# A graph network on one core: 4 KB of a partition for GpSimd's transfer descriptors instead of the default

## The chip, the core and the metric

One of the cores of a Trainium2 chip runs the whole kernel. The metric is the device time of one execution in microseconds, as the median of several runs. TensorE (PE) multiplies matrices, VectorE (DVE) and ScalarE (ACT) work on elements, GpSimd (POOL) issues the gathers of this kernel, SyncE (SP) issues plain transfers. The engines run their own instruction streams and wait for one another through semaphores.

## The reference

There are 12,500 nodes with 32 features and 200,000 edges sorted by destination. Two residual blocks follow one another. The first is an equivariant message layer: a small network of the edge weight makes radial factors, they are multiplied with the direction of the edge and the features of the source node, and the messages are summed at the destination. The second is three graph convolutions, each of which gathers the rows of the source nodes, scales them and sums them at the destination:

```python
h = jnp.maximum(_layernorm(x, axis=-1), 0.0)
x = x + _L0_gnn_ref(h, edge_weight, edge_attr_3, edge_index, L0_gnn_w1, L0_gnn_b1, L0_gnn_w2, L0_gnn_b2)
h = jnp.maximum(_layernorm(x, axis=-1), 0.0)
x = x + _L1_gnn_ref(h, edge_index, L1_gnn_W1, L1_gnn_b1, L1_gnn_W2, L1_gnn_b2, L1_gnn_W3, L1_gnn_b3)
...
def _gcn_conv(x, src, dst, norm, W, b, n_nodes):
    h = x @ W
    msg = h[src] * norm[:, None]
    out = jax.ops.segment_sum(msg, dst, num_segments=n_nodes)
    return out + b
```

What matters here is `Fj = features[src]` in the first layer and `h[src]` in the convolutions: rows of a table are fetched by an index for each edge.

## The kernel before

Four stages run one after another: the message layer (stage 0) and three convolutions (stages 1 to 3). Each writes a table of node rows to HBM and then fetches rows of it by the sources of the edges. A group is 1024 edges, held as 8 tiles of 128 (`TPG = 8`). For a group, SP loads 1024 indices into `idx`, and POOL issues eight indirect transfers in line 768, each of which fetches 128 rows of the table, one for each partition, into one tile of `rows`. Stage 0 gathers all 196 groups in this way; the convolutions gather 92, 100 and 64 groups (`GATHERED`), and take the remaining edges from tables on the core by TensorE, so that they need no transfer. That is 452 groups of 8, or 3616 gathers.

`rows` and `idx` have four slots (`UNROLL = 4`). POOL runs ahead of the consumers by that many groups: at the start of a stage it issues 32 gathers without waiting for a consumer, and from then on it waits, before the first gather of a group, until the slot of four groups ago has been read. In stage 0 the reader is ACT, which copies the gathered rows out in lines 864 to 871 (`rows_copied`); in the convolutions it is TensorE, which sums the rows against a one-hot matrix in line 2137 (`group_summed`). Each gather increases the slot's semaphore `gathered`, for which ACT in stage 0 and PE in the convolutions wait before they read the slot. Between gathers of one group POOL has no wait written in the code:

```python
for j in range(TPG):
    col = j % 2 * KS + j // 2
    (pool.indirect_dma_start(rows_3[:, r, j, :] if n in (1, 3) else rows[:, r, j, 0:WIDTH[n]], None, tables[n],
                             bass.IndirectOffsetOnAxis(ap=idx[:, r, col:col + 1], axis=0))
         .then_inc(gathered[r], 16))
```

A gathered row has 32 float values in stage 0, 96 half-precision values in stages 1 and 3, and 128 float values in stage 2. All other transfers are issued by SP and ACT. The descriptors of POOL's gathers (what to move from where to where) are written by GpSimd into a scratch that the program sets aside in the core's memory when it is built, in line 2257. The kernel's tiles are allocated one after another by name; none of its sizes, loops or orders is computed from what memory is left.

## Time and profile before

| | |
|---|---|
| median of three runs | 8061.44 us (8028.29 to 8071.3) |
| span of the profiled execution | 8083.0 us; no other time of that execution is recorded |
| TensorE busy | 5256.2 us, 65% of the span, at a mean granted clock of 0.721 |
| VectorE busy | 3618.0 us, 45% |
| GpSimd busy | 3513.2 us, 43%, of which 3486.8 us are the 3616 gathers |
| ScalarE busy | 2730.5 us, 34% |
| mean traffic of the transfer engines | 50 GB/s |

The profiled execution's span is 0.27% above the median of the three runs, within what the runs show among themselves (0.53% from the fastest to the slowest). A gather's record on POOL covers the time that GpSimd works on it; the rows land later, and the traffic rows of the transfer queues show when. The queue of POOL's gathers is q0. "Issue" is time in which an engine waits for nothing that the profile shows.

The stages lie at about 34 to 3110 us (stage 0, after the preparation with which its first gathers overlap), 3168 to 4700 us (stage 1), 4778 to 6810 us (stage 2) and 6888 to 8045 us (stage 3).

### The profile page before, as it was taken

What the parts mean: (1) busy time and instruction counts of PE and PEld (TensorE: products, weight loads), DVE (VectorE), ACT (ScalarE), POOL (GpSimd) and SP (SyncE); (2) the same over time, 40 slices, a digit from 0 to 9 for tenths busy, and PEclk for the clock granted to TensorE, in tenths of its full rate; (3) what the DMA queues carried; (4) which work ended last, traced back from release to release, by engine and by line L of the source; (5) the groups of instructions that cost most, each with busy time, mean ns of one, the idle gap of its engine ahead of it and who ended that gap; (6) DMA issues with size and microseconds to landing.
All of it is one profiled execution on the core that took longest, in us unless ns stands there. A gap on an engine that the chain in (4) does not pass through costs nothing.

```text
span 8083.0 us, 169450 instructions
## 1 busy us (share of the span) xinstructions
PE 5256.2 (65%) x62463; PEld 3511.6 (43%) x62464; DVE 3618.0 (45%) x8469; ACT 2730.5 (34%) x6550; POOL 3513.2 (43%) x3660
## 2 busy tenths in 40 slices
PE   4777677776767775554544557777777778455555
PEld 2444344443434443333333345555555556333333
DVE  6666566665656656444444442222222223333334
ACT  3333333333333333444444432222222223222222
POOL 5545445444444542444444434333333332444442
PEclk8877788787877776555555567887777788565566
DMA  2111111111111113222222221111111112222223
GB/s 66 26 26 27 24 26 27 26 26 24 27 24 26 26 25 37 59 55 55 55 55 55 55 80 55 57 56 53 56 55 53 55 55 83 68 79 81 78 82 87
DMA packets 494908, 400.37 MB, mean 50 GB/s; under 512 B 269575, under 2 KB 454828, under 8 KB 493537
## 3 DMA queue, kind: packets, MB, share of 16 engines
q10 hardware_dynamic: 146996, 207.67, 7.6%
q0 software_dynamic: 115712, 109.02, 7.1%
q1 hardware_dynamic: 231536, 74.48, 4.2%
q8 instruction: 459, 7.52, 0.4%
q14 instruction: 205, 1.68, 0.1%
HBM read 375.52 MB, written 15.29 MB: 48 GB/s over the span
## 4 chain that ended last, share of the span: by engine, by line
PE 38%; another core or an unknown queue 22%; DVE 18%; issue 17%; ACT 2%; DVEq 1%; DMA 1%; ACTq 0%; SPq 0%
PE radial L2051 14%; PE sums L1926 5%; DVE scratch L1344 4%; DVE scratch L1336 4%; PE sums L2137 4%; PE psX L2066 3%; PE psT L2066 3%; PE radial L1911 2%; PE psX L2069 2%; DVE scratch L1354 2%; PE psT L2069 1%; DVE shared L1310 1%; PE radial L2033 1%; PE radial L1908 1%
## 5 line engine op out<-in xcount | busy, mean ns | idle before, releaser
L768 POOL DMA_INDIRECT rows<-table,idx x3616 | 3486.8, 964 | 4415.6 <-PE sums L2137 2099.7
L2051 PE MATMUL radial<-arena,shared 128*32 128x96 bf16 (+1 forms) x31200 | 1469.7, 283 | 1072.6 <-issue 907.8
L2051 PEld LDWEIGHTS radial<-arena,shared 128*32 128x32 bf16 (+1 forms) x31200 | 848.1, 120 | 1551.6 <-issue 1311.4
L1926 PE MATMUL sums<-scratch,onehot 128*64 128x264 f32 (+1 forms) x9408 | 1134.5, 393 | 378.2 <-DVE scratch L1361 207.2
L1926 PEld LDWEIGHTS sums<-scratch,onehot 128*64 128x64 f32 x9408 | 818.2, 161 | 924.6 <-issue 480.7
L834 ACT ACTIVATE dist<-iota,rel 128x64 f32<-128x64 f32 (+1 forms) x2368 | 619.5, 342 | 1190.4 <-PE sums L1926 790.0
L1597 DVE TENSOR_SCALAR shared<-scratch,line 128x640 bf16<-128x640 bf16 (+1 forms) x906 | 408.3, 451 | 1367.9 <-remote 1102.7
L991 ACT CAST scratch<-radial 128x480 bf16<-128x480 f32 x860 | 470.8, 556 | 1593.4 <-remote 985.1
L1911 PE MATMUL radial<-shared 64*128 64x384 f32 x3136 | 880.9, 583 | 81.4 <-issue 77.8
L1336 DVE TENSOR_TENSOR scratch<-radial,shared 128x512 f32<-128x512 f32 x784 | 536.4, 684 | 740.4 <-remote 704.1
L1344 DVE TENSOR_TENSOR scratch<-radial,shared 128x768 f32<-128x768 f32 x784 | 741.6, 946 | 0.0
L987 ACT COPY scratch<-radial 128x384 f32<-128x384 f32 x350 | 167.3, 478 | 1275.4 <-remote 824.9
L1908 PE MATMUL radial<-shared 64*128 64x384 bf16 x1568 | 304.2, 370 | 403.2 <-DVE scratch L1344 239.6
L1626 DVE TENSOR_TENSOR shared<-radial,shared 128x480 bf16<-128x480 bf16 x860 | 345.0, 402 | 354.3 <-remote 231.3
L857 ACT ACTIVATE shared<-shared,b1c,w1c 128x512 f32<-128x512 f32 x196 | 256.9, 1311 | 657.1 <-remote 642.3
L1911 PEld LDWEIGHTS radial<-shared 64*128 64x128 f32 x3136 | 371.7, 222 | 206.1 <-issue 203.5
L1623 DVE TENSOR_TENSOR shared<-iota,shared 128x480 f32<-128x480 f32 x350 | 230.1, 657 | 394.9 <-remote 182.3
L2069 PE MATMUL psT<-shared,scratch 128*96 128x96 bf16 x2150 | 252.7, 271 | 203.0 <-issue 107.9
L2069 PE MATMUL psX<-shared,scratch 128*96 128x96 bf16 x2150 | 242.8, 264 | 187.3 <-issue 107.7
L1908 PEld LDWEIGHTS radial<-shared 64*128 64x128 bf16 x1568 | 81.9, 96 | 648.3 <-issue 321.1
L2137 PE MATMUL sums<-onehot,rows 128*128 128x80 f32 (+1 forms) x2844 | 346.5, 286 | 25.9 <-issue 24.9
L2137 PEld LDWEIGHTS sums<-onehot,rows 128*128 128x128 f32 (+1 forms) x2844 | 310.3, 196 | 77.3 <-issue 65.6
(236 smaller groups left out, 5445.4 us busy)
## 6 DMA issues: line engine op xcount, KB each, us to landing
scratch<-places_d ACTq DMA_DIRECT2D x242, 800.0 KB
rows<-table,idx POOLq DMA_INDIRECT x3616
shared<-in_edge_weight SPq DMA_DIRECT2D x390, 128.0 KB
idx<-in_src SPq DMA_DIRECT2D x451, 4.0 KB
table<-arena SPq DMA_DIRECT2D x24, 256.0 KB, 2.7
table<-arena SPq DMA_DIRECT2D x2, 1176.0 KB, 10.6
accT<-in_edge_attr SPq DMA_DIRECT2D x2, 1152.0 KB
table<-arena SPq DMA_DIRECT2D x24, 96.0 KB, 2.0
```

Source lines behind the costliest of these rows:

```text
L768: (pool.indirect_dma_start(rows_3[:, r, j, :] if n in (1, 3) else rows[:, r, j, 0:WIDTH[n]], None, tables[n], bass.IndirectOffsetOnAxis(ap ...
L834: ins = nc.scalar.activation(dist[:, j, 0:span], iota[:, 0:span], ACT.Abs, scale=-1.0, bias=rel[:, bass.ds(step.tile(u) + j, 1)])
L991: nc.scalar.copy(taken[n][:, h, :, :], radial[0][:, h, 0:KC * F3].rearrange("p (t f) -> p t f", f=F3)).then_inc(bucket_copied, 1)
L1336: prod = v.tensor_tensor(msg[:, h, t:t + 2, 0:2 * SEG0].rearrange("p t (m s) -> p t m s", s=16), R[:, :, 0:256].rearrange("p t (m s) -> p ...
L1344: last = v.tensor_tensor(msg[:, h, t:t + 2, SEG0 + 16 * (MUL + 1):TAIL0].rearrange("p t (n s) -> p t n s", s=16), R[:, :, 256:384].unsquee ...
L1908: nc.tensor.matmul(radial[q % 2][:, k, 0:RDIM], ones_h[half, :], bias_rows[half, :], start=True, stop=False, tile_position=(k * HID0, 0))
L1911: last = nc.tensor.matmul(radial[q % 2][:, k, 0:RDIM], hid[half, u % 2, q, :], w2n[half, 0, :], start=False, stop=True, tile_position=(k * ...
L1926: last = nc.tensor.matmul(there, onehot[:, u % 2, 4 * h + t, 0:SW], taken_from, start=(h + q + part == 0), stop=(h == 1 and q == 1 and par ...
L2051: last = nc.tensor.matmul(d, from_src[n][:, h, i, t, :], table_of(n, s), start=True, stop=True, tile_position=(0, 32 * i))
L2066: last = nc.tensor.matmul((psX if v % 2 else psT)[0:BWIN, 0:HID], to_dst[n][:, h, t, :], taken[n][:, h, t, :], start=(c + t == 0), stop=(c ...
L2069: last = nc.tensor.matmul((psX if v % 2 else psT)[0:w, 0:BWIN], taken[n][:, h, t, :], to_dst[n][:, h, t, :], start=(c + t == 0), stop=(c * ...
L2137: mm = nc.tensor.matmul(sums[0:w, u % 2, 0:CWIN], far_rows[j], (onehot if n == 2 else onehot_3)[0:counts[j], u % 2, j, 0:CWIN], start=(j = ...
```

## The change

The program is built with a scratch of 4096 bytes of each partition for GpSimd's transfer descriptors, where before it took the default. Nothing else is edited. The built program has the same instructions in the same order on all five engines.

```diff
-    nc = bacc.Bacc("TRN2", target_bir_lowering=False, num_devices=1)
+    nc = bacc.Bacc("TRN2", target_bir_lowering=False, num_devices=1, dynamic_dma_scratch_size=4096)
```

## Rows read from the trace of the kernel before

**Rows 1.** The page: busy time by engine, then the last chain by engine
```profile
PE 5256.2 (65%) x62463; PEld 3511.6 (43%) x62464; DVE 3618.0 (45%) x8469; ACT 2730.5 (34%) x6550; POOL 3513.2 (43%) x3660
...
PE 38%; another core or an unknown queue 22%; DVE 18%; issue 17%; ACT 2%; DVEq 1%; DMA 1%; ACTq 0%; SPq 0%
```

**Rows 2.** The page's groups: the gathers, and the sums that read them (busy, mean | idle)
```profile
L768 POOL DMA_INDIRECT rows<-table,idx x3616 | 3486.8, 964 | 4415.6 <-PE sums L2137 2099.7
...
L2137 PE MATMUL sums<-onehot,rows 128*128 128x80 f32 (+1 forms) x2844 | 346.5, 286 | 25.9 <-issue 24.9
```

**Rows 3.** POOL's waits: 77 to 3110 us (stage 0)
```profile
POOL rows L768 <- ACT shared L871: 1040.6, 166, 20.3
POOL rows L768 <- issue: 453.7, 1373, 2.0
```

**Rows 4.** POOL's waits: 3229 to 4700, 4860 to 6810, 6900 to 8045 us
```profile
POOL rows L768 <- PE sums L2137: 604.2, 88, 22.2
...
POOL rows L768 <- PE sums L2137: 974.1, 94, 14.7
...
POOL rows L768 <- PE sums L2137: 499.6, 59, 12.7
```

**Rows 5.** All waits, whole run: the three largest that a transfer ends
```profile
POOL rows L768 <- DMA table<-arena: 109.4, 1, 109.4
...
POOL rows L768 <- DMA idx<-in_src: 28.8, 1, 28.8
...
ACT shared L969 <- DMA scratch<-places_d: 22.3, 16, 10.3
```

**Rows 6.** Timeline of POOL in stage 0: start, length, idle before it
```profile
1990.83 0.94 POOL L768 DMA_INDIRECT rows<-table,idx  x1 [5.05 <-ACT shared L871]
1992.08 0.95 POOL L768 DMA_INDIRECT rows<-table,idx  x1 [0.30 <-issue]
...
1999.81 0.94 POOL L768 DMA_INDIRECT rows<-table,idx  x1 [0.30 <-issue]
2006.41 0.94 POOL L768 DMA_INDIRECT rows<-table,idx  x1 [5.66 <-ACT shared L871]
```

**Rows 7.** Instructions of the tile rows: duration ns min/median/max, first and last start
```profile
L768 POOL DMA_INDIRECT rows<-table,idx x3616: 938/944/3341, 34.7 to 8022.5; - x191
...
L864 ACT COPY shared<-rows x196: 434/453/461, 76.1 to 3098.3; 128x192 f32<-128x192 f32 x196
...
L1310 DVE TENSOR_TENSOR shared<-arena,rows x196: 739/751/816, 77.8 to 3103.7; 128x576 f32<-128x576 f32 x196
```

**Rows 8.** Transfer traffic, 2000.8 to 2005.8 us, in 40 slices of 0.125 us
```profile
DMA  0000033000000000000000000000000000245445
...
q0 software_dynamic: 32, 0.02, 1.9%
```

**Rows 9.** Transfer traffic, 7060 to 7070 us, in 40 slices of 0.25 us
```profile
DMA  9999999996340003300024000330000610000002
```

**Rows 10.** Timeline of POOL at the start of stage 1
```profile
3168.58 0.94 POOL L768 DMA_INDIRECT rows<-table,idx  x1 [109.39 <-DMA table<-arena]
3169.83 0.94 POOL L768 DMA_INDIRECT rows<-table,idx  x1 [0.30 <-issue]
...
3207.83 0.94 POOL L768 DMA_INDIRECT rows<-table,idx  x1 [0.30 <-issue]
3230.93 0.94 POOL L768 DMA_INDIRECT rows<-table,idx  x1 [22.15 <-PE sums L2137]
```

**Rows 11.** The page's transfer queues: packets, MB, share of 16 engines
```profile
q0 software_dynamic: 115712, 109.02, 7.1%
```

**Rows 12.** Timeline of PE there: the first sum of gathered rows
```profile
3229.34 0.84 PE L2137 MATMUL sums<-onehot,rows 128*96 128x80 bf16 x8 [0.26 <-issue]
```

## The prediction

> **What bounds the kernel now.** I read the chain of work that ended last first. It is made of PE (38%), DVE (18%), unattributed time (22%) and "issue" (17%); POOL isn't in it at all [rows 1]. Next I asked whether anything that POOL does is nevertheless late for somebody. Its gathers are 3616 records of 964 ns in the mean, 3486.8 us, beside 4415.6 us of idle time before them [rows 2]. That idle time is POOL waiting for its consumers: in stage 0 it waits 1040.6 us in 166 waits for ACT to empty a slot [rows 3], and in the three convolutions 604.2, 974.1 and 499.6 us in 88, 94 and 59 waits for TensorE's sums [rows 4]. In the other direction there is no wait to find. The sums that read gathered rows stand idle for 25.9 us in all, 24.9 of them "issue" [rows 2], and among the waits that a transfer ends the largest are for the tables, the indices and the places, none for gathered rows [rows 5]. So gathers are a producer with slack, throttled by the four slots.
>
> How much slack. A group of eight gathers costs POOL 8 x 1.25 us = 10.0 us: 0.94 for the record and 0.30 or so between records, and the eighth starts 8.98 us after the first [rows 6]. Stage 0 needs one group every (3098.3 - 76.1) / 195 = 15.5 us (the copies of line 864) [rows 7]. A gather there may take up to 15.5 / 8 = 1.94 us, start to start, before POOL would set the pace. The convolutions are looser: 10.0 us of work plus waits of 604.2 / 88 = 6.9, 974.1 / 94 = 10.4 and 499.6 / 59 = 8.5 us [rows 4].
>
> **The change, part by part.** No instruction is added, removed or moved; what is smaller is the room for descriptors that GpSimd has written and the transfer engines have not yet used up. Three things could cost or gain.
>
> First, *waiting for room*. What has to be in the scratch at once is what is under way. The gather that starts at 1999.81 us has its traffic in slices 6 and 7 of 0.125 us from 2000.8, so it is done by about 2001.7, 1.9 us after its start; no traffic of queue q0 follows until the next group begins at 2006.41 [rows 6, 8]. At 1.25 us from start to start, 1.9 us means two gathers under way at most. In the worst stretch I found the transfer engines are full for 2.5 us with other traffic [rows 9]; an estimate from that is (1.9 + 2.5) / 1.25 = 3.5, so four under way. The one place where many follow each other is the start of a stage: 32 gathers without a pause, from 3168.58 to 3207.83 us, 31 steps of 1.27 us [rows 10]. There too only two are under way at any moment. The rows say nothing about how many gathers the smaller scratch holds. If it holds three or more, the wait is 0 nearly always; if it holds one, every gather waits for its predecessor (priced below as a rival). I take 0: the row nearest to this is the burst of 32 without a stop, which needs room for two at a time, and the change leaves a scratch in place, so that the price needs a room of less than two.
>
> The Trainium skill speaks to this: "DMA: Bandwidth & Descriptors", sections "Terms" and "SWDGE vs HWDGE vs iDMA", has the descriptors at 16 bytes each in rings in core memory, and "SBUF — State Buffer", section "SBUF size: 192, 224, or 256?", gives 16 KiB of a partition for them. By these pages an estimate of the new room is 4096 / 16 = 256 descriptors a ring, and with eight rows and one completion for each of 16 engines it is 256 / 9, some 28 gathers, where about 113 fitted; that would be seven times the four under way, and the sum stays 0. The same skill has a warning against too small a scratch ("Debugging Trainium Hangs", "Descriptor Overflow": too many descriptors for the carveout hang the kernel); it is about one transfer that outgrows the scratch, and no run here shows it. The packet count fits eight rows and a completion to an engine: 115712 packets are 32 a gather, two for each of 16 engines [rows 11].
>
> Second, *going round more often*. A smaller scratch is reused sooner. A cost for that is not identified in the trace. From below it is nothing: the median gather is 944 ns against a minimum of 938 [rows 7], so no recurring surcharge is visible in half of the records. From above I take the longest record, 3341 ns, 2.4 us over the median [rows 7]. Even if every group paid that once, a group would be 12.4 us of POOL against 15.5, and the time would not move. Taken as 0, with a wide cover: 5.5 us a group in stage 0, more elsewhere. Were the cover gone, each further microsecond a group would cost 196 us in stage 0 alone. At a stage's start the same holds: in stage 1 the first sum comes at 3229.34, 60 us after the first gather and 20 us after the 32nd has finished [rows 10, 12].
>
> Third, *addresses*. If the tiles are laid out behind the scratch, all of them move by the same amount. The trace has instructions that run over slots at different addresses: ACT's copy from `rows` takes 434 to 461 ns, DVE's product with it 739 to 816 with a median of 751 [rows 7]. If the move brought every DVE instruction of the chain to the best case, 1.6% of DVE's 18% share is 0.3%, or 23 us faster; at the worst, 8.7% of 18% is 1.6%, or 126 us slower. I take 0, since the medians sit near the low end whichever slot is used, and a common shift leaves the distances between tiles as they are.
>
> The sum: 8083.0 + 0 + 0 + 0 = 8083.0 us for the profiled execution. It stands 21.6 us (0.27%) above the median of the three runs, 8061.44; measured against that, I forecast 8061 us.
>
> **The rivals.**
>
> *Room for a single gather (slower).* POOL would start a gather only when the one before has landed. Start to start that is 1.9 us, or 2.2 with the 0.30 between records [rows 6, 8]. Below 1.94 us it still costs nothing; that is the point from which it decides. At 2.2 a group takes 17.6 us: (17.6 - 15.5) x 196 = 412 us in stage 0, (17.6 - 16.9) x 92 = 64 us in stage 1, nothing in stages 2 and 3 (18.5 us and more). The time would be 8061 + 476 = 8537 us; halfway, at 2.07, (16.6 - 15.5) x 196 = 216, so 8277. For it speaks only that the rows don't show the size of the room; against it that two to four gathers overlap now without a trace of waiting. Chance 4%.
>
> *The reuse stalls POOL longer than a group's slack (slower).* Not one short wait but a stop until some larger amount is free, over 5.5 us a group in stage 0. In stage 0 the longest such gap in mid-group is 2.0 us now [rows 3]. Each microsecond over the slack is 196 us, so 8100 to 8300. Together with an unlucky move of addresses (up to 8187) 4%.
>
> *Faster.* The gathers' records carry (964 - 944) x 3616 = 72 us over their median in all [rows 2, 7]. Should shorter use of the memory remove them, POOL would wait 72 us longer for its consumers, and the end would not move: 8061. Only the move of addresses reaches the chain, with 23 us at best: 8038, still inside what can't be told. A time below 8021 would need something that I can't name. Chance 5%.
>
> *The change does nothing at all*, because the size is not what limits or because the setting has no effect: 8061 as well, and this case can't be told from my forecast by the time. It is part of the forecast's chance.
>
> **How the numbers follow.** The forecast, no change, has 87%. Runs of one kernel spread here over 43 us, 8028.29 to 8071.3, so a median can differ by some 0.5%, which is about what a measurement can tell from no change. Within 0.5% is 8021 to 8102. Slower is 4 + 4 = 8%, faster 5%. The range leaves out the two tails and no more: from 8020, below the best address case and the fastest run, to 8102, which takes in a few gathers' stalls that add up to 40 us; it holds some 85%.
>
> **What the profile of the changed kernel would show.** If each step is right: 3616 gathers with a minimum and median within some ns of 938 and 944, starts 1.25 us apart, the 32 at the start of stage 1 over 39 us again, POOL's waits for ACT and for the sums near 1040 and 2100 us, and no POOL in the chain. If room runs out, there are longer records or longer "issue" gaps inside a group, and POOL's waits for its consumers shrink by the same amount; a burst of 32 would slow down after the gather that no longer fits, and its number would be the room. If reuse costs something, the median stays and a record at a regular distance is long. If addresses count, lines 864 and 1310 change their medians. The prediction is wrong if PE or ACT wait for gathered rows, or if the time leaves the range while POOL's rows stay as they are.

## The result: 0.6% faster, all of it in stage 0

| | before | after |
|---|---|---|
| median (runs) | 8055.7 us (14: 8006.26 to 8081.11) | 8004.6 us (14: 7968.04 to 8042.09) |
| profiled execution, span | 8083.0 | 8017.9 |
| ratio, 95% interval | | 0.9941 [0.9921, 0.996] |

The time fell by 51 us. That is just outside the half per cent within which I had put 87%, and below the range; the interval does not reach 1. A ratio, here and below, counts the runs within 1.5% of a kernel's quickest, which are all or nearly all of them except for 4k_stop_in_group (three of ten). The page of the kernel after, busy time by engine, the last chain by engine and the group of the gathers (to be held against [rows 1, 2]):

```profile
PE 5338.1 (67%) x62463; PEld 3530.4 (44%) x62464; DVE 3626.4 (45%) x8469; ACT 2739.8 (34%) x6550; POOL 3530.1 (44%) x3660
...
PE 41%; another core or an unknown queue 21%; DVE 17%; issue 17%; ACT 2%; DVEq 1%; ACTq 0%; DMA 0%; SPq 0%
...
L768 POOL DMA_INDIRECT rows<-table,idx x3616 | 3503.6, 969 | 4334.1 <-PE sums L2137 2149.0
```

No engine works less. The instructions of the tile `rows` after (minimum, median, maximum in ns; first and last start), to be held against [rows 7]:

```profile
L768 POOL DMA_INDIRECT rows<-table,idx x3616: 942/947/3340, 35.1 to 7957.8; - x191
...
L864 ACT COPY shared<-rows x196: 436/453/467, 76.6 to 3006.1; 128x192 f32<-128x192 f32 x196
...
L1310 DVE TENSOR_TENSOR shared<-arena,rows x196: 745/753/804, 78.2 to 3011.5; 128x576 f32<-128x576 f32 x196
```

The durations stand; what moved is the last start of line 864's copies, from 3098.3 to 3006.1 us. That line runs once a group through stage 0, so its first and last start measure the stage: 3022.2 us before, 2929.5 after, 92.7 less. Stages 1 to 3 (from the first gather of one to that of the next, or to the end) take 1610, 2110 and 1194 us before and 1612, 2131 and 1198 after: stage 2 gave back some 20. In the result and the first two sets of experiments, stage 2 takes 2127 to 2135 us in the five profiles with 4 KB and 2106 to 2117 in the four with 16 KB, so this loss goes with the size; what causes it is not shown.

Where the time of stage 0 had gone is seen in two views. First, POOL's timeline before, at one place of stage 0 (start, length, idle before it and what ended that):

```profile
796.79 0.94 POOL L768 DMA_INDIRECT rows<-table,idx  x1 [5.56 <-ACT shared L871]
799.59 0.94 POOL L768 DMA_INDIRECT rows<-table,idx  x1 [1.86 <-issue]
...
817.52 0.95 POOL L768 DMA_INDIRECT rows<-table,idx  x1 [0.30 <-issue]
831.27 0.94 POOL L768 DMA_INDIRECT rows<-table,idx  x1 [12.80 <-ACT shared L871]
```

Between a group's first and second gather POOL stands for 1.86 us, where 0.30 is usual. The trace has 36 such stops, of 1.81 to 1.87 us, and 16 of them lie in stage 0: the first after gather 113, then one after each 96 gathers, always after the first of a group. (One place of the 37 has none: 17 gathers into stage 2, before which POOL had waited 83 us.) After the stop, fifteen gathers follow without a pause, and the next group waits 12.80 us. The kernel after has no gap over 0.32 us inside any group.

Second, the other engines around that stop, in the kernel before (their timelines; ACT's copies of line 864 stand for the groups):

```profile
805.25 0.81 PE L1911 MATMUL radial<-shared 64*128 64x384 f32 x4
```
```profile
811.97 0.21 DVE L1382 TENSOR_TENSOR accT<-accT,psT 33x64 f32 x1 [7.03 <-remote]
...
821.05 0.69 DVE L1336 TENSOR_TENSOR scratch<-radial,shared 128x512 f32<-128x512 f32 x1 [8.02 <-remote]
```
```profile
794.39 0.45 ACT L864 COPY shared<-rows 128x192 f32<-128x192 f32 x1 [0.34 <-DVE scratch L1344]
804.43 0.46 ACT L864 COPY shared<-rows 128x192 f32<-128x192 f32 x1 [0.20 <-DVE scratch L1344]
828.85 0.45 ACT L864 COPY shared<-rows 128x192 f32<-128x192 f32 x1 [1.42 <-DVE scratch L1344]
```

TensorE's products into `radial` end, by the record, at 805.25 + 0.81 = 806.06 us. DVE's line 1336 reads `radial`, is idle, and starts at 821.05: 15 us later, 2.6 us after the last of the fifteen gathers has ended (817.52 + 0.95). "Remote" is what the profile writes when it finds no releaser that ended shortly before; this program has one core. The trace also keeps the times of the semaphore updates, and they say on which side the delay lies: the update that this wait of line 1336 is for belongs to a matmul of line 1911 that ended, by the record, at 805.25; it is noted at 821.02, and DVE starts 0.03 us later. Over stage 0, TensorE's updates come 1.9 us after the recorded end in the median and more than 5 us after it in 26% of the cases; of ACT's and DVE's none comes 1 us late. So the readers are not slow; TensorE's work, or the signal of its end, is late (the recorded ends of matmuls are modelled, so the trace can't tell these two apart). The copies of line 864 come 10.0 us and then 24.4 us apart, where 15.5 is usual: 3.5 us lost over the pair. In each of the three 16 KB profiles such pairs (a step of 9 to 10 us and one of 21 to 27) stand at almost every twelfth group, 12, 24, 36, ..., and twelve groups are 96 gathers. The waits of the whole run, before and then after:

```profile
ACT dist L834 <- PE sums L1926: 790.0, 142, 20.5
DVE scratch L1336 <- remote: 704.1, 268, 13.1
...
DVE accT L1382 <- remote: 306.7, 38, 16.8
```
```profile
DVE scratch L1336 <- remote: 869.8, 337, 8.2
...
ACT dist L834 <- PE sums L1926: 527.3, 131, 16.2
...
DVE accT L1382 <- remote: 52.2, 15, 13.7
```

The wait of line 1382, as in the example, fell from 306.7 to 52.2 us and the wait of line 834 for the sums from 790.0 to 527.3; that of line 1336 rose from 704.1 to 869.8, so the change removes some of these waits and not the cause of all of them.

### The profile page after: what moved, and what is told of

The parts are those of the page before. It is cut to its first block, busy times and chain, and to the rows that moved or that the text cites. A ratio compares the mean times of both kernels' runs of the same rounds, so it can differ in the third digit from the quotient of the medians.

```text
span 8017.9 us, 169450 instructions
## 1 busy us (share of the span) xinstructions
PE 5338.1 (67%) x62463; PEld 3530.4 (44%) x62464; DVE 3626.4 (45%) x8469; ACT 2739.8 (34%) x6550; POOL 3530.1 (44%) x3660
## 4 chain that ended last, share of the span: by engine, by line
PE 41%; another core or an unknown queue 21%; DVE 17%; issue 17%; ACT 2%; DVEq 1%; ACTq 0%; DMA 0%; SPq 0%
PE radial L2051 14%; PE sums L1926 6%; DVE scratch L1344 4%; DVE scratch L1336 4%; PE sums L2137 4%; PE psX L2066 4%; PE psT L2066 3%; PE radial L1911 3%; PE psX L2069 2%; PE psT L2069 2%; DVE shared L1310 1%; DVE scratch L1354 1%; PE radial L1908 1%; PE radial L2033 1%
## 5 line engine op out<-in xcount | busy, mean ns | idle before, releaser
L768 POOL DMA_INDIRECT rows<-table,idx x3616 | 3503.6, 969 | 4334.1 <-PE sums L2137 2149.0
L2051 PE MATMUL radial<-arena,shared 128*32 128x96 bf16 (+1 forms) x31200 | 1492.8, 285 | 1075.0 <-issue 918.6
L1926 PE MATMUL sums<-scratch,onehot 128*64 128x264 f32 (+1 forms) x9408 | 1151.6, 398 | 124.0 <-issue 93.2
L1911 PE MATMUL radial<-shared 64*128 64x384 f32 x3136 | 917.0, 605 | 63.0 <-issue 54.3
L1336 DVE TENSOR_TENSOR scratch<-radial,shared 128x512 f32<-128x512 f32 x784 | 538.3, 687 | 905.8 <-remote 869.8
L834 ACT ACTIVATE dist<-iota,rel 128x64 f32<-128x64 f32 (+1 forms) x2368 | 621.7, 344 | 903.2 <-PE sums L1926 527.3
```

Of the source, the lines that this page charges most:

```text
L834: ins = nc.scalar.activation(dist[:, j, 0:span], iota[:, 0:span], ACT.Abs, scale=-1.0, bias=rel[:, bass.ds(step.tile(u) + j, 1)])
L1336: prod = v.tensor_tensor(msg[:, h, t:t + 2, 0:2 * SEG0].rearrange("p t (m s) -> p t m s", s=16), R[:, :, 0:256].rearrange("p t (m s) -> p ...
L1911: last = nc.tensor.matmul(radial[q % 2][:, k, 0:RDIM], hid[half, u % 2, q, :], w2n[half, 0, :], start=False, stop=True, tile_position=(k * ...
L1926: last = nc.tensor.matmul(there, onehot[:, u % 2, 4 * h + t, 0:SW], taken_from, start=(h + q + part == 0), stop=(h == 1 and q == 1 and par ...
L2051: last = nc.tensor.matmul(d, from_src[n][:, h, i, t, :], table_of(n, s), start=True, stop=True, tile_position=(0, 32 * i))
```

## Experiments

All ratios are against the kernel before in the same set of runs, on one chip; sets differ by some 1% in pace (before: 7978 to 8079 us). "Long groups" are steps between two copies of line 864 in stage 0 of over 18 us, of 195; "stops" are POOL's idle times of over 0.8 us inside a group of stage 0, or as the text says.

| kernel | ratio | stage 0, us | stops | long groups |
|---|---|---|---|---|
| before (first profile) | 1 | 3022.2 | 16 | 30 |
| again_16k | 1.0015 | 3015.2 | 16 | 26 |
| 16k_shifted | 1.000 | 2979.1 | 16 | 21 |
| again_4k | 0.9931 | 2951.8 | 0 | 12 |
| 4k_old_places | 0.9933 | 2933.6 | 0 | 11 |
| 16k_one_more | 0.9995 | 3010.5 | 16 | 28 |
| 4k_hold_in_group, 4k_hold_between | 0.9933, 0.9934 | 2944.2, 2928.3 | 0 | 15, 9 |
| 8k_old_places | 1.0121 | 3064.3 | 47 late starts | 37 |
| 4k_stop_in_group | see below | 3105.6 | 47 put in | 71 |
| 4k_stop_after_group | 0.9931 | 2924.0 | 0 | 23 |
| 4k_late_start | 1.0129 | 3084.3 | 47 late starts put in | 61 |
| 4k_spread | 0.9479 | 2554.2 | spread | 2 |
| 16k_spread | 0.9433 | 2544.2 | spread | 2 |
| 2k_old_places, 2k_beside_4k | 0.9985, 0.993 | 3003.7, 2958.9 | 0 | 46, 39 |
| 4k_beside_2k | 0.9915 | 2970.1 | 0 | 44 |
| 1k_old_places | 0.9146 | 2645.0 | 196 | 12 |
| 4k_spread_all | 0.8509 | 2566.2 | spread | 2 |

**The size or the places?** Four kernels: the default written out, the change again, the change with all tiles at the old addresses, and the default with all tiles 2048 bytes higher.

```diff
 again_16k:      +num_devices=1, dynamic_dma_scratch_size=16384
 again_4k:       +num_devices=1, dynamic_dma_scratch_size=4096
 4k_old_places:  +num_devices=1, dynamic_dma_scratch_size=4096   and ahead of accT: +sb("pad", [P, 3072])
 16k_shifted:    ahead of accT: +sb("pad", [P, 512])
```

> The default size written out, 16384 bytes; every tile at the address that it had before. All theories expect the time of before, some 8055 us, ratio 1.00 within 0.3%. It gives a second profile of before, for one question: does stage 0 (the copies of line 864, from the first to the last start) again take 3022 us with stalled groups of 20 to 26 us at every twelfth group, as in the first profile of before, or was that this one execution? If the change acts by the pattern of stalls, the stalls are there again.

> The change once more, with all tiles 12288 bytes lower, as in the change itself. All theories expect the changed time, some 8005 us, ratio 0.994. Its profile tells whether stage 0 again takes some 2930 us with three or four stalled groups, and whether the other stages again are some 27 us longer than before.

> The scratch has 4096 bytes, and a tile of 12288 bytes that nothing uses is allocated in front of the others, so that every tile stands where it stood before. Theory A (the places of the tiles decide): 8055 us, ratio 1.00, with the stalls of before in stage 0. Theory B (the size of the scratch decides): 8005 us, ratio 0.994, stage 0 near 2930 us. Theory C (any small shift in time moves a pattern of stalls, neither size nor place as such): a ratio anywhere from 0.990 to 1.005 that follows neither. The median gather record of 947 ns, against 944 before, returns if it belongs to the smaller scratch, and goes back to 944 if it belongs to the places.

> The default scratch, and a tile of 2048 bytes that nothing uses in front of the others, so that every tile is 2048 bytes higher than before (there is no room for more). Theory A (places): the time may differ from 8055 us by some tenths of a per cent in either direction. Theory B (size): 8055 us, ratio 1.00. Theory C (any small shift): anywhere from 0.990 to 1.005.

Measured: 1.0015 [0.9996, 1.0034], 0.9931 [0.9905, 0.9957], 0.9933 [0.9907, 0.9959], 1.000 [0.998, 1.002]. The size decides; addresses do nothing that these runs can tell. The median gather record, 944 or 947 ns, follows neither (947 in again_16k, 944 in again_4k). One line of each of two profiles (line 864: durations, first and last start):

```profile
L864 ACT COPY shared<-rows x196: 430/453/466, 76.3 to 3091.5; 128x192 f32<-128x192 f32 x196
```
```profile
L864 ACT COPY shared<-rows x196: 431/452/461, 76.6 to 3028.4; 128x192 f32<-128x192 f32 x196
```

again_16k, then again_4k: 63.4 us less of stage 0. The mean of the three 16 KB profiles is 3005.5 us, of the three 4 KB ones (after among them) 2938.3; 67 us for 16 stops are 4.2 us a stop of 1.55.

**Moving the stop, and other sizes.** One more gather ahead was to shift the default's stops to a group's end; 24 register additions were to be a stop in the 4 KB kernel.

```diff
 16k_one_more, ahead of stage 0's groups (left out: two small tiles, one memset, and a semaphore merged with `made`):
+    pool.indirect_dma_start(more_rows[:, :], None, tables[0], ...).then_inc(more, 16)
+    pool.wait_ge(more, 16)
 4k_hold_in_group, after gather j == 0 of group u == 2 (4k_hold_between: j == TPG - 1):
+    for _ in range(12): pool.reg_add(turn[3], turn[3], 1); pool.reg_add(turn[3], turn[3], -1)
 8k_old_places:  dynamic_dma_scratch_size=8192 and ahead of accT: +sb("pad", [P, 2048])
```

> The scratch stays at the default; one gather into a tile that nobody reads is issued ahead of stage 0's first. Theory, the stop: with the default scratch POOL stops once in 96 gathers, in the kernel before after the first gather of a group (gathers 113, 209, ... in the order of issue), and that stop in mid-group is what the smaller scratch removes. One more gather ahead moves every stop by one, to the end of a group, where POOL waits anyway: the time falls to that of 4 KB, ratio 0.993, some 8025 us on a chip where the kernel before takes 8080, and stage 0 falls from about 3015 to about 2940 us. Rival, the size: a larger scratch costs time in another way (what the descriptors' writes or reads cost in it), wherever the stops lie: ratio 1.000, stage 0 unchanged.

> 4 KB scratch; in each of the 47 middle rounds of stage 0's loop POOL does 24 register additions after the first gather of the third group, so that a stop like that of the default scratch (about 1.5 us, whatever 24 additions take) comes back in mid-group, three times as often. Theory, the stop: each costs what one of the 16 in the kernel before cost, about 4 us, so stage 0 grows by up to 47 x 4 = 190 us against 4 KB and the time goes to about 8200 us (ratio 1.015 to 1.02). Rival, the size: POOL has 5.5 us a group to spare, the stop costs nothing and the time is that of 4 KB, ratio 0.993.

> The same 24 register additions as in 4k_hold_in_group, but after the eighth gather of the third group, where POOL waits for a slot anyway. Theory, the stop in mid-group: no cost, ratio 0.993 as with 4 KB. If POOL's time in itself were short, it would cost as much as in mid-group.

> Scratch of 8 KB, all tiles at the addresses of the kernel before. Theory, the stop: what counts is whether POOL stops in mid-group. If a stop comes each time the scratch is full and frees most of it, 8 KB has about twice as many as the default, and where they fall decides: after the first full scratch of some 56 gathers they would fall at a group's end, ratio 0.993; in mid-group twice the loss, ratio 1.007. If the smaller scratch simply has no stops, ratio 0.993 with none in the trace. Rival, the size in itself, in proportion: halfway between, ratio 0.9965 or so.

Measured: 0.9995 [0.9976, 1.0014], 0.9933, 0.9934, 1.0121 [1.0075, 1.0167]. The first three settle nothing about the stop. In 16k_one_more the stops stayed after the first gather of the same groups, one later in the order of issue; why the extra gather did not shift them is not shown. In the two hold kernels the additions left no gap at all (the trace has them as two fused register instructions a round), so they are two more runs of 4 KB. 8 KB was a surprise: no gap inside a group, and yet the slowest of the sizes. ACT's last copies of two groups and POOL's next starts there:

```profile
1893.84 0.24 ACT L872 COPY shared<-rows 128x64 f32<-128x64 f32 x1
1909.38 0.24 ACT L872 COPY shared<-rows 128x64 f32<-128x64 f32 x1
```
```profile
1894.85 0.94 POOL L769 DMA_INDIRECT rows<-table,idx  x1 [2.75 <-ACT shared L872]
1911.23 0.94 POOL L769 DMA_INDIRECT rows<-table,idx  x1 [6.27 <-issue]
```

From the release (1893.84 + 0.24) the first group starts after 0.77 us, as everywhere with 16 and 4 KB; the second after 1.61. The stop is there too, at a group's start: the same 0.85 us on the fourth group of each round of the loop, 47 times, every 32 gathers. Stage 0 is 126 us longer than with 4 KB, 2.7 us for each. So my expectation that a stop between groups is free was wrong: free is only one that ends before the slot is released.

**A stop put in.** An empty loop on POOL's sequencer (0.23 us a turn in the trace, not the 0.3 of my expectations) does what the additions didn't. These four kernels have it in stage 0 alone.

```diff
 4k_stop_in_group, after gather j == 0 of group u == 2, middle rounds (4k_stop_after_group: j == TPG - 1):
+    with pool.Fori(0, 10): pool.wait_ge(made, 9)
 4k_late_start, between the wait for the slot and the first gather of group u == 3:
+    with pool.Fori(0, 3): pool.wait_ge(made, 9)
 4k_spread, after each gather j < TPG - 1 of every group of the middle rounds:
+    with pool.Fori(0, 5): pool.wait_ge(made, 9)
```

> 4 KB scratch, and in each of the 47 middle rounds of stage 0's loop POOL's sequencer goes ten times round an empty loop (about 0.3 us a time) after the first gather of the third group: some 1.5 us more than the gather hides, the stop that the default scratch makes at this place once in three rounds. (24 register additions in the earlier run left no gap at all: they were folded into one instruction and hidden behind the gather.) Theory, the stop: each costs some 4 us like the 16 of the kernel before, so stage 0 grows by up to 190 us over 4 KB; time about 8150 to 8210, ratio 1.010 to 1.018. Rival, slack: POOL has 5.5 us a group to spare, and only the size of the scratch counts: ratio 0.993.

> The same ten turns after the eighth gather of the third group, before POOL waits for the next slot. Theory, the stop: they lie in time in which POOL waits anyway; ratio 0.993, stage 0 as with 4 KB. If the turns themselves cost something (POOL's stream of instructions, say), it is seen here.

> 4 KB scratch, three turns of the empty loop (about 0.9 us) after the wait for the slot and before the first gather of the fourth group, in each of the 47 rounds: the 0.86 us by which the fourth group starts late in each round with 8 KB. Theory, the stop: like 8 KB, some 145 us slower than 4 KB (3 us a round for 0.9 us of stop), ratio about 1.01. Rival, slack: 0.993.

Measured: 4k_stop_after_group 0.9931 [0.99, 0.9962], 4k_late_start 1.0129 [1.0062, 1.0196], 4k_stop_in_group 1.0025 [0.9972, 1.0078]. Its ten runs spread over 7973.62 to 8175.74 us, median 8118.55 against 8000.98 before, 1.5% more; why they spread so far is not known. Its profile is of a run near the median (span 8117.1). POOL's timeline of 4k_stop_in_group; line 864 (here 867) of it, of 4k_stop_after_group and of 4k_late_start; and of 4k_late_start ACT's last copy of a group and POOL's next start:

```profile
2037.83 0.95 POOL L768 DMA_INDIRECT rows<-table,idx  x1 [12.51 <-ACT shared L874]
2040.60 0.95 POOL L768 DMA_INDIRECT rows<-table,idx  x1 [1.82 <-issue]
```
```profile
L867 ACT COPY shared<-rows x196: 430/456/464, 75.1 to 3180.7; 128x192 f32<-128x192 f32 x196
```
```profile
L867 ACT COPY shared<-rows x196: 432/453/467, 75.6 to 2999.6; 128x192 f32<-128x192 f32 x196
```
```profile
L867 ACT COPY shared<-rows x196: 433/455/466, 76.4 to 3160.7; 128x192 f32<-128x192 f32 x196
```
```profile
2029.71 0.24 ACT L874 COPY shared<-rows 128x64 f32<-128x64 f32 x1
```
```profile
2031.40 0.94 POOL L771 DMA_INDIRECT rows<-table,idx  x1 [5.72 <-issue]
```

The gap of 1.82 us is the default's stop copied. The same turns cost nothing after a group. At a group's start POOL comes 1.45 us after the release (2029.71 + 0.24) instead of 0.76, and 47 such delays of 0.69 us cost 3084.3 - 2924.0 = 160.3 us of stage 0, 3.4 for each. In the group, the ratios (1.0025 and 0.9931) make it some 75 us, 1.6 us for each stop of 1.5; in the profiled run it is 3105.6 - 2924.0 = 181.6 us of stage 0, 3.9 for each. So with the size held at 4 KB a stop costs time, which is shown; the price in the group, one to two and a half times the stop's length, is less sure than at the start, where it is five times. All this although POOL waits 982.4 us for its slots in stage 0 even now (after, the waits that answer to [rows 3]):

```profile
POOL rows L768 <- ACT shared L871: 982.4, 183, 20.6
POOL rows L768 <- issue: 419.1, 1356, 2.2
```

**Is the burst itself on the cycle?** If results of TensorE come through only at certain points of a run of gathers, lengthening every run should cost its full length. I expected +2 us a group:

> 4 KB scratch, five turns of the empty loop (about 1.5 us, 0.3 more than the gather hides) after each of the first seven gathers of every group of the 47 middle rounds: a burst of eight takes some 12 instead of 9.9 us, of the 15.5 that a group has. Theory, the burst is on stage 0's cycle (sums and copies go on only when a burst is through): stage 0 grows by about 2 us a group, 188 x 2 = 380 us, ratio about 1.04. Rival, slack as in the prediction: 5.5 us a group are free, and the time is that of 4 KB, ratio 0.993.

Measured: 0.9479 [0.9426, 0.9532], five per cent *faster*. Both theories missed. POOL's timeline of 4k_spread, its line 864, its waits and its chain:

```profile
2001.14 0.95 POOL L768 DMA_INDIRECT rows<-table,idx  x1 [1.67 <-issue]
2003.02 0.95 POOL L768 DMA_INDIRECT rows<-table,idx  x1 [0.94 <-issue]
2004.62 0.95 POOL L768 DMA_INDIRECT rows<-table,idx  x1 [0.65 <-issue]
2006.20 0.95 POOL L768 DMA_INDIRECT rows<-table,idx  x1 [0.64 <-issue]
```
```profile
L867 ACT COPY shared<-rows x196: 435/454/464, 75.2 to 2629.4; 128x192 f32<-128x192 f32 x196
```
```profile
ACT shared L867 <- DMA rows<-table,idx: 1371.6, 181, 8.4
```
```profile
issue 35%; PE 34%; another core or an unknown queue 9%; DVE 7%; POOLq 7%; POOL 3%; ACT 3%; DVEq 1%; DMA 1%; ACTq 0%; SPq 0%
```

The group of eight now takes 12.9 us instead of 9.9, and the step from group to group fell from 15.5 to 13.2 us. Only now do ACT's copies wait for gathered rows (1371.6 us): POOL has become what sets the pace. The waits of DVE's lines 1336 and 1382 for "remote" (here lines 1339 and 1385) are gone from the waits' first 60 rows: line 1336's fell from 869.8 us after to 26.0. Of TensorE's semaphore updates in stage 0, 1% are more than 5 us late, against 23% after. "Another core or an unknown queue" fell from 21% to 9% of the chain; this number alone would prove little, since the chain now runs through POOL's pauses too ("issue" rose from 17% to 35%). So in this kernel that entry was in large part results of TensorE that reached DVE and ACT late while gathers ran without a pause; with gaps of 0.6 us and more after most gathers they come through. Which part of the chip holds them no row names; that stays open. TensorE's clock has a part that is not separated: the mean granted clock in stage 0 is 0.89 here and 0.80 after, and the matmuls of line 1926 (here 1929) take 360 ns instead of 399. One ninth more clock is no account of updates that come 5 to 16 us late, but how much of the 5% is shorter matmuls no run tells, nor why the clock rose. The later stages, untouched by this edit, keep their matmuls' mean (line 2051: 285 ns after, 284 here).

**The rest of the cause.** Six more kernels: the default with spread gathers, smaller sizes, and spread gathers in the three convolutions too (`n == 0` left out of 4k_spread's condition).

```diff
 16k_spread:     as 4k_spread, without dynamic_dma_scratch_size
 2k_old_places, 2k_beside_4k:  dynamic_dma_scratch_size=2048, +sb("pad", [P, 3584])
 1k_old_places:  dynamic_dma_scratch_size=1024, +sb("pad", [P, 3840])
 4k_spread_all:  +if not step.peeled and j < TPG - 1: with pool.Fori(0, 5): pool.wait_ge(made, 9)
 4k_beside_2k:   as 4k_old_places
```

> The default scratch with the same five turns of the empty loop after each of the first seven gathers of a group as in 4k_spread (there: ratio 0.948). Theory, a stop costs because it lengthens or delays a burst of gathers behind which TensorE's results of stage 0 are held: with the bursts broken up the 16 stops of stage 0 have little to hold, at most their own 1.5 us each, 25 us: ratio 0.948 to 0.952, no groups of 25 us. Rival, the stops or the size cost by themselves: 50 to 65 us above 4k_spread, ratio 0.955 or more.

> Scratch of 2 KB, all tiles at the addresses of the kernel before. Theory, the stop: the time follows the stops that the trace shows. None, as with 4 KB: 0.993. One in each of stage 0's rounds, as with 8 KB: 1.01; more often, slower still. A size that lowers the time by itself would give less than 4 KB, 0.990.

> Scratch of 1 KB, all tiles at the addresses of the kernel before. Theory, the stop: no stop, 0.993. The rival of the prediction in which room runs out: if 1 KB holds less than the two gathers that are under way, the gathers come some 2 us apart instead of 1.25, which in the prediction's sum was +476 us (8537); after 4k_spread, where gathers further apart made the kernel faster, it could as well be -5%.

> As 4k_spread, but the turns also in the middle rounds of the three convolutions. If TensorE's results are held behind bursts there too, stages 1 to 3 (1593, 2089 and 1184 us in 4k_spread) fall, and the time is below 7573 on that chip, ratio below 0.945. If not, 0.948, or a little more where a stage's later gathers are waited for.

> Scratch of 4 KB, tiles at the addresses of the kernel before, on the same chip as 2 KB. Ratio 0.993 as in the four runs with 4 KB so far; fewer groups of more than 18 us in stage 0 than with 2 KB (46 there), and some 3.5 to 4 us less of stage 0 for each that is missing.

> Scratch of 2 KB again. The run of 2 KB had no stop of POOL in its trace and yet 46 groups of more than 18 us and a ratio of 0.9985. Theory, the stop alone: that was chance, 0.993 here. Rival, a long group comes whenever a result of TensorE slips through ahead of a burst, and a stop is only one way to that: 0.998 again with 40 or more long groups and no stop.

16k_spread measured 0.9433 [0.94, 0.9467]: with the runs of gathers broken up, the default is as quick as 4 KB (stage 0 2544.2 and 2554.2 us), although POOL still stands for 2.35 us at 15 of the 16 places of the stops. So there the stops cost nothing that can be told, and neither does the size. 2 KB measured 0.9985 [0.9956, 1.0014], a miss: without a stop it should have been 0.993. Again, it measured 0.993 [0.9896, 0.9965], beside 4 KB with 0.9915 [0.988, 0.9949] in the same set: no difference between the two is shown, and 4 KB did not have fewer long groups, as I had expected, but 44 against 39. No stop is in any of these three traces, and with 4 KB the result and the first two sets had 6 to 15 long groups. So a stop is one way to a long group, not the only one; why their number differs from set to set is not known.

1 KB measured 0.9146 [0.912, 0.9173]. POOL's timeline there, one group, and line 864 (here 865):

```profile
2014.60 0.94 POOL L769 DMA_INDIRECT rows<-table,idx  x1 [5.60 <-ACT shared L872]
...
2022.10 0.94 POOL L769 DMA_INDIRECT rows<-table,idx  x1 [0.30 <-issue]
2025.00 0.95 POOL L769 DMA_INDIRECT rows<-table,idx  x1 [1.96 <-issue]
```
```profile
L865 ACT COPY shared<-rows x196: 436/456/468, 75.4 to 2720.4; 128x192 f32<-128x192 f32 x196
```

Here POOL stops before the eighth gather of every group, 452 times for about 2 us, as if room for seven had run out. I had expected no stop and 0.993, or by the prediction's sum a longer time, or after 4k_spread 5% less; it is 8.5% faster, in all stages (1, 2 and 3 take 1479, 1937 and 1119 us, against 1594, 2094 and 1178 in 4k_beside_2k). That the pause lets results through, as in 4k_spread, is argued from the updates (in stage 0, 12% are more than 5 us late); why a pause in every group gains where one in every fourth group costs is open. 4k_spread_all, 0.8509 [0.848, 0.8539], is the quickest: 6788.7 us beside 7978.38. Its chain, and POOL's wait for the sums:

```profile
PE 35%; issue 34%; POOLq 9%; another core or an unknown queue 7%; DVE 7%; POOL 4%; ACT 3%; DVEq 1%; DMA 1%; ACTq 0%; SPq 0%
```
```profile
POOL rows L768 <- PE sums L2140: 696.6, 162, 21.3
```

POOL waits 696.6 us for the sums instead of 2099.7 [rows 2], and the convolutions take 1391, 1679 and 991 us.

## The prediction, step by step

*What bounds the kernel.* "POOL isn't in it at all" was true of the chain as printed, and wrong as a conclusion. The same row said "another core or an unknown queue 22%" [rows 1], and I passed over it as unattributed time. In a program on one core that entry is a question. 4k_spread and 4k_spread_all answer a good part of it: it falls from 22% to 9% and 7% when gathers pause, with the waits that it stood for in stage 0. A wait whose releaser the profile can't find may be due to an engine that nobody waits for by name.

*First, waiting for room*: right for 4 KB. The 32 gathers of a stage's start still follow each other without a gap over 0.32 us, as in [rows 10]. The estimate from the Trainium skill ("DMA: Bandwidth & Descriptors", section "Terms", and "SBUF — State Buffer", section "SBUF size: 192, 224, or 256?") gave 113 gathers in the default and 28 in 4 KB. The trace of before agrees with the first, since the first stop comes after gather 113, and by the same sum 1 KB holds 7, which is where its stops are. 16k_one_more does not agree: with one gather more ahead, the first stop came after the 114th. Nor do the runs bear out 28: no stop is seen with 4 KB or 2 KB. So what decides where POOL stops is not shown. Why these two have none, and why the stops come back after 96, 32 and 8 gathers with 16, 8 and 1 KB, is open too.

*Second, going round more often*: the step that failed, twice. I looked for a surcharge in the gathers' durations, found none, and wrote that no cost was visible. It was in the idle time before them. I quoted the longest "issue" wait of stage 0, 2.0 us [rows 3], as the longest gap in mid-group, which was a misreading (that one stands before a group's first gather, at 1778 us; the longest in mid-group is 1.87), and I didn't ask how often gaps of nearly that length came and how far apart. There are 16, every 96 gathers. So there was a cost before, and the smaller scratch removes it rather than adding to it. Then I priced it with POOL's slack of 5.5 us a group, "taken as 0, with a wide cover". The cover isn't there: stage 0 takes 67 us less without the 16 stops (3005.5 and 2938.3), 4.2 us for each, and 47 delays of 0.69 us put into the 4 KB kernel cost 3.4 us each. The term that I put at 0 measured -67 us in stage 0, while the whole time fell by 51. The slack was right as a sum of POOL's own time; it left out that results of TensorE come late while gathers run.

*Third, addresses*: right, 0 [4k_old_places, 16k_shifted]; the durations of lines 864 and 1310 stand [rows 7].

*The rivals.* "Room for a single gather" was to give 8537 us; no size came to that, and the only one that stops in every group is 8.5% faster. "The reuse stalls POOL longer" is what 8 KB does (1.012), with 0.85 us a round, far under the 5.5 us from which I let it decide. "Faster ... would need something that I can't name": it was this.

*The list of signs*: with 4 KB the durations and the 32 gathers stayed, and POOL's wait for the sums (2149.0 us). POOL's wait for ACT was to stay near 1040 and fell to 982.4 us, with stage 0 itself. "The time leaves the range while POOL's rows stay as they are" was to show the prediction wrong, and nearly so it came: the 36 gaps of 1.86 us, 16 of them in stage 0, are what left POOL's rows.

## What to carry to other kernels

Look at the idle time before a repeated instruction, not only at its duration, and ask of each outlier at what distance it returns. In this kernel the slack of one engine was no cover for a stop while a part of the chain had no named releaser: put the stop in at a place of your choice, in the kernel whose rest you know, and measure its price. Where long runs of gathers stand beside waits for "another core or an unknown queue", try them with pauses before tuning their descriptors' room: here the room was worth 0.6%, the pauses 15%.

## What was not expected of the hardware

- With the default scratch POOL stops for 1.55 us more than usual once in 96 gathers of 128 rows, with 8 KB for 0.85 us once in 32 (as seen at a group's start), with 1 KB for about 1.7 us before each eighth; with 4 and 2 KB no stop is seen.
- While eight gathers or more follow each other 1.25 us apart, TensorE's semaphore updates come late: in stage 0 before, 26% of them more than 5 us after the matmul's recorded end, in the place shown nearly 16 us; ACT's and DVE's come within 1 us. With 0.6 us and more between most gathers 1% are that late, and with this in all stages the whole kernel takes 0.851 of its time.
- Register additions on POOL's sequencer between two gathers (24 of them, two fused instructions in the trace) leave no gap between the gathers' records; ten turns of an empty loop, 0.23 us each, leave one of 1.5 us more than usual.
